# State product and values on 64x64 tiles, scores ahead of skip, the next x mixed ahead of the weighing, residual sums behind both norms

## What was changed

The product of state and q (`from_state`) and that of the weighted scores and values (`numerators`) are cut into blocks of 64 contracted rows by 64 output rows. The state product has 32 matmuls in place of 16. The values have 24 in place of 16: of the four blocks of each head the one whose keys all come after its queries is left out, as its scores are masked to zero. They come in two passes, so that the blocks with keys of the lower and upper half write different banks at a time, and the second pass waits for semaphores that TensorE itself sets in the first one and in the state product. Scores now come ahead of the skip projection, and the state product behind the transposes of k. On VectorE the next x is normalised ahead of the second tile's bias sums, and it is mixed ahead of the weighing of the second tile's scores; skip, silu and weighted keys stand behind the weighing. On GpSimd the sums of the residual (`front_base`) stand behind the norms of both tiles.

```diff
--- before.py
+++ after.py
@@ -35,9 +35,9 @@
     for h in range(2):
         front = kind == "body" or h == 0
         out += [(p, h, 0) for p in ("r", "v", "skip", "kt")]
-        out += [(p, h, 1) for p in ("o", "r", "v", "skip")]
+        out += [(p, h, 1) for p in ("o", "r", "v")]
         out += [(p, h + 1, 0) for p in ("xf", "xa")] if front else []
-        out += [("kt", h, 1)]
+        out += [(p, h, 1) for p in ("skip", "kt")]
         ahead = iter(FRONT)
         for end in HALF_END:
             if end:
@@ -692,6 +692,8 @@
         sc_emptied = [sem(f"sc_emptied{j}") for j in range(2)]
         masked = sem("masked")
         num_filled = sem("num_filled")
+        rows_swapped = sem("rows_swapped")
+        state_applied = sem("state_applied")
         num_emptied = sem("num_emptied")
         state_reset = sem("state_reset")
         cols_ready = sem("cols_ready")
@@ -895,6 +897,8 @@
                     mm = pe.matmul(bank, lhs[1], w[0][:, k, :], start=False, stop=k == nk - 1)
                 mm.then_inc(filled, 1)
 
+            block_of = [slice(0, T // 2), slice(T // 2, T)]
+
             def scores(b, h, c):
 
                 t = slice(c * T, (c + 1) * T)
@@ -925,21 +929,43 @@
                     pe.wait_ge(state_reset, b + 1)
                 pe.wait_ge(num_emptied, t + 1)
                 pe.wait_ge(q_dec_ready, t + 1)
+                settle(pe, pe_settled)
                 for j in range(PAIRS):
-                    for i in range(2):
-                        p = slice(HD * i, HD * (i + 1))
-                        pe.matmul(num_ps[:, i, j * HW:(j + 1) * HW], q_dec[p, j, :], state[p, j, :],
-                                  start=j == 0, stop=False, skip_group_check=True)
+                    for i, t2 in ((0, 0), (1, 1), (0, 1), (1, 0)):
+                        p, q = block_of[i], block_of[t2]
+                        mm = pe.matmul(num_ps[q, i, j * HW:(j + 1) * HW], q_dec[p, j, q], state[p, j, :],
+                                       start=j == 0, stop=False, skip_group_check=True)
+                mm.then_inc(state_applied, 1)
+
+            def weighted_values(c, i, j, keys, queries):
+
+                hd = 2 * j + i
+                p, q = block_of[keys], block_of[queries]
+                return pe.matmul(num_ps[q, i, j * HW:(j + 1) * HW], dec[c][p, i, j, q],
+                                 v_sb[p, hd * HW:(hd + 1) * HW], start=False, stop=True, skip_group_check=True)
 
             def numerators(kind, b, h, c):
 
                 emptied(kind, b, ("v", h, c))
                 for i in range(2):
                     pe.wait_ge(sc_emptied[i], sc_free(b, h, c, 1, i))
-                    for j in range(PAIRS):
-                        hd = 2 * j + i
-                        mm = pe.matmul(num_ps[:, i, j * HW:(j + 1) * HW], dec[c][:, i, j, :],
-                                       v_sb[:, hd * HW:(hd + 1) * HW], start=False, stop=True, skip_group_check=True)
+                settle(pe, pe_settled)
+                for j in range(PAIRS):
+                    weighted_values(c, 0, j, 0, 0)
+                    weighted_values(c, 0, j, 0, 1)
+                    mm = weighted_values(c, 1, j, 1, 1)
+                mm.then_inc(rows_swapped, 1)
+                pe.wait_ge(state_applied, tile_of(b, h, c) + 1)
+                settle(pe, pe_settled)
+                for j in range(2):
+                    weighted_values(c, 1, j, 0, 0)
+                pe.wait_ge(rows_swapped, tile_of(b, h, c) + 1)
+                settle(pe, pe_settled)
+                for j in range(PAIRS):
+                    if j + 2 < PAIRS:
+                        weighted_values(c, 1, j + 2, 0, 0)
+                    weighted_values(c, 1, j, 0, 1)
+                    mm = weighted_values(c, 0, j, 1, 1)
                 mm.then_inc(num_filled, 1)
 
             def state_update(kind, b, h, c):
@@ -1024,12 +1050,12 @@
                             tokens(kind, b, h, c, "o", xa_t[h], wo, KD)
                         tokens(kind, b, h, c, "r", xa_t[h], wr, KD)
                         tokens(kind, b, h, c, "v", xa_t[h], wv, KD)
-                        tokens(kind, b, h, c, "skip", xc, ws, KP)
                         if c == 1 and front:
                             transposes_x(kind, b, h + 1, n + 1)
                         scores(b, h, c)
+                        tokens(kind, b, h, c, "skip", xc, ws, KP)
+                        k_tokens(kind, b, h, c)
                         from_state(b, h, c)
-                        k_tokens(kind, b, h, c)
                         numerators(kind, b, h, c)
                         if not (h == 1 and c == 1):
                             state_update(kind, b, h, c)
@@ -1234,13 +1260,15 @@
         def _(pool):
             TILE_STEPS = 11
 
-            def front_base(kind, n, h):
-
-                pool.wait_ge(xh_ready, n + 1)
+            def base_stored(kind, n):
+
                 if kind != "first":
-
                     for c in range(2):
                         pool.wait_ge(out_stored[c], 16 * n)
+
+            def front_base(kind, n, h):
+
+                pool.wait_ge(xh_ready, n + 1)
                 nc.gpsimd.tensor_tensor(base[h][:], xin[:], xf[:], ALU.add).then_inc(x_used, 1)
                 pool.wait_ge(x_used, n + 1)
                 nc.gpsimd.tensor_tensor(base[h][:], base[h][:], bd_all[:].unsqueeze(1).to_broadcast([T, 2, D]),
@@ -1325,12 +1353,13 @@
                     mask(b, h, 1)
                     gain(b, h, 0)
                     scaled = norm_scale(b, h, 0)
+                    if front:
+                        base_stored(kind, n + 1)
                     norm(b, h, 0, *scaled)
-                    if front:
-                        front_base(kind, n + 1, (h + 1) % 2)
                     gain(b, h, 1)
                     norm(b, h, 1, *norm_scale(b, h, 1))
                     if front:
+                        front_base(kind, n + 1, (h + 1) % 2)
                         front_add(kind, b, h + 1, (h + 1) % 2)
 
             front_first()
@@ -1613,25 +1642,24 @@
                         x_stats(dve, n + 1)
                     for c in range(2):
                         if c == 1:
+                            if front:
+                                x_normalise(kind, n + 1)
                             add_bias(kind, b, h, 1, "o")
                         add_bias(kind, b, h, c, "r")
                         v_copy(kind, b, h, c)
-                        if c == 1 and front:
-                            x_normalise(kind, n + 1)
-                        q_decayed(kind, b, h, c)
-                        skip(kind, b, h, c)
                         if c == 0:
                             weigh_scores(b, h, 0)
-                            silu_r(b, h, 0)
-                            k_weighted(kind, b, h, 0)
-                            gate_skip(b, h, 0)
-                        else:
-                            silu_r(b, h, 1)
-                            weigh_scores(b, h, 1)
-                            k_weighted(kind, b, h, 1)
+                        q_decayed(kind, b, h, c)
+                        if c == 1:
                             if front:
                                 x_low(kind, b, h + 1, n + 1, h2)
                                 mix(kind, b, h + 1, n + 1, h2)
+                            weigh_scores(b, h, 1)
+                        skip(kind, b, h, c)
+                        silu_r(b, h, c)
+                        k_weighted(kind, b, h, c)
+                        if c == 0:
+                            gate_skip(b, h, 0)
                         if c == 0:
                             decay_state(b, h, 0)
                         gate_heads(b, h, c)
```

## The program it belongs to

```python
xn = _layernorm(x, ln_g, ln_b)
x_t = xn @ W_up_l.T + b_up_l
r_t = xn @ W_up_r.T + b_up_r
x_c = silu(_causal_conv_feat(x_t, conv_w, conv_b))
x_skip = x_c @ W_skip.T + b_skip
q, k, v = ...        # from x_c, x_c and x_t, 8 heads of 64
o = sigmoid(x_t @ W_o.T + b_o)
def step(carry, inp):
    ...
    c = fe[:, :, None, None] * c + ie[:, :, None, None] * jnp.einsum('bhd,bhe->bhde', vt, kt)
    n = fe[:, :, None] * n + ie[:, :, None] * kt
    num = jnp.einsum('bhde,bhe->bhd', c, qt)
    den = jnp.maximum(jnp.sum(n * qt, -1, keepdims=True), 1.0)
    return ((c, n, m_t), num / den)
...
out = (_layernorm(o * h, mh_g, mh_b) + x_skip) * silu(r_t)
return out @ W_down.T + b_down + x
# and beside it:
xr = mu_r * x + (1.0 - mu_r) * x_prev;  xk = mu_k * x + (1.0 - mu_k) * x_prev
out = sigmoid(xr @ W_r.T) * (square(relu(xk @ W_k.T)) @ W_v.T)
```

## Baseline

| what | value |
|---|---|
| time, median of three runs | 1626.49 us (1626.31 to 1627.01) |
| the profiled execution's own time, and its span | 1628.76 us, span 1627.0 us |
| TensorE matmul busy | 1594.3 us, 98% of the span |
| TensorE weight load busy (overlaps the matmuls) | 1452.2 us, 89% |
| VectorE busy | 1221.1 us, 75% |
| GpSimd busy | 1016.4 us, 62% |
| ScalarE busy | 759.6 us, 47% |
| share of TensorE in the chain that ended last | 87% |
| granted TensorE clock, mean | 0.994 of full speed |

### Its profile

The page is one execution under the profiler, slowest core; times in us unless marked ns, Lnnn a source line. Parts: engine busy times, 40 slices in busy tenths (PEclk is TensorE's granted clock), DMA queues, the critical chain, the costliest instruction groups (busy, mean ns, idle before and its releaser), DMA issues.

```text
span 1627.0 us, 37011 instructions
## 1 busy us (share of the span) xinstructions
PE 1594.3 (98%) x12793; PEld 1452.2 (89%) x12793; DVE 1221.1 (75%) x2834; ACT 759.6 (47%) x1793; POOL 1016.4 (62%) x1506
## 2 busy tenths in 40 slices
PE   7899999999999999999999999999999999999996
PEld 4789999999999999999999999999899999999995
DVE  4587777787777787777788777778777778777774
ACT  3454355445445445444544435544444544444541
POOL 6275656676666666565666565667565667656565
PEclk9999999999999999999999999999999999999997
DMA  7011112101112101111201112111111110111110
GB/s 243 24 34 50 46 52 52 36 25 52 49 46 52 51 11 52 49 46 52 52 23 39 49 46 52 52 31 31 49 46 51 52 40 22 52 49 46 53 37 18
DMA packets 110283, 77.60 MB, mean 48 GB/s; under 512 B 5776, under 2 KB 106528, under 8 KB 110256
## 3 DMA queue, kind: packets, MB, share of 16 engines
q1 hardware_dynamic: 109392, 76.99, 17.4%
q10 hardware_dynamic: 864, 0.27, 0.1%
HBM read 68.33 MB, written 8.91 MB: 47 GB/s over the span
## 4 chain that ended last, share of the span: by engine, by line
PE 87%; DVE 5%; DMA 1%; issue 1%; ACT 1%; POOL 1%; SPq 0%; POOLq 0%; DVEq 0%; ACTq 0%
PE ring L814 14%; PE ring L816 13%; PE ring L815 13%; PE ring L893 9%; PE ring L895 9%; PE ring L894 9%; PE num_ps L941 5%; PE sc_ps L909 4%; PE num_ps L931 3%; PE ring L918 2%; PE sc_ps L951 2%; PE ring L808 2%; PE ring L962 2%; DVE mixed L1398 1%; PE ring L864 1%
## 5 line engine op out<-in xcount | busy, mean ns | idle before, releaser
L1186 ACT ACTIVATE dec<-dec,cols_aw 128x128 f32<-128x128 f32 x512 | 156.6, 391 | 96.0 <-DMA dec<-row_scratch 95.9
L1262 POOL TENSOR_SCALAR_AFFINE_SELECT dec<-dec 128x1024 f32<-128x1024 f32 x64 | 70.2, 1097 | 180.6 <-ACT dec L1186 180.6
L1268 POOL TENSOR_TENSOR sr<-sr,mhg_all 128x512 f32<-128x512 f32 x64 | 86.4, 1350 | 134.9 <-DVE sk L1515 134.9
L814 PE MATMUL ring<-xc_hi,wk_hi 128*128 128x256 f32 x512 | 146.4, 286 | 0.0
L814 PE MATMUL ring<-xc_hi,wq_hi 128*128 128x256 f32 x512 | 143.8, 281 | 0.0
L816 PE MATMUL ring<-xc_hi,wq_lo 128*128 128x256 f32 x512 | 143.8, 281 | 0.0
L815 PE MATMUL ring<-xc_lo,wq_hi 128*128 128x256 f32 x512 | 143.8, 281 | 0.0
L815 PE MATMUL ring<-xc_lo,wk_hi 128*128 128x256 f32 x512 | 143.8, 281 | 0.0
L816 PE MATMUL ring<-xc_hi,wk_lo 128*128 128x256 f32 x512 | 143.7, 281 | 0.0
L1194 ACT ACTIVATE k_w<-sr 128x512 f32<-128x512 f32 x64 | 39.9, 623 | 204.1 <-DVE sr L1500 204.1
L1254 POOL TENSOR_TENSOR base<-base,xa 128x512 f32<-128x512 f32 x32 | 41.3, 1292 | 132.5 <-DVE xa L1480 132.5
(11 more groups left out here) (264 smaller groups left out, 5573.1 us busy)
## 6 DMA issues: line engine op xcount, KB each, us to landing
dec<-row_scratch SPq DMA_DIRECT2D x128, 256.0 KB, 4.1
g_all<-row_scratch SPq DMA_DIRECT2D x64, 256.0 KB, 4.1
xin<-in_L_attn_x_dram SPq DMA_DIRECT2D x32, 256.0 KB, 2.7
out_dram<-base SPq DMA_DIRECT2D x64, 128.0 KB, 2.2
stage<-in_L_attn_W_v_dram SPq DMA_DIRECT2D x1, 1024.0 KB, 8.1
stage<-in_L_attn_W_o_dram SPq DMA_DIRECT2D x1, 1024.0 KB, 11.3
stage<-in_L_attn_W_q_dram SPq DMA_DIRECT2D x1, 1024.0 KB, 13.5
stage<-in_L_attn_W_k_dram SPq DMA_DIRECT2D x1, 1024.0 KB, 15.7
```

Of the source, the lines that this page charges most:

```text
L814: pe.matmul(dst, w[0], act[0], start=first, stop=False, skip_group_check=True)
L1186: ins = nc.scalar.activation(dec[c][:, j, i, :], dec[c][:, j, i, :], ACT.Exp, scale=-1.0, bias=cols_aw[:, c, hd:hd + 1])
L1262: nc.gpsimd.affine_select(out=d, in_=d, compare_op=ALU.is_ge, fill=0.0, base=0, pattern=[[0, H], [1, T]], channel_multiplier=-1).then_inc( ...
L1268: nc.gpsimd.tensor_tensor(sr[c][:], sr[c][:], mhg_all[:], ALU.mult).then_inc(gain_ready, 1)
```

## Expected

It took TensorE as the bound (busy 1594.3 of 1627.0 us). Per sequence 2 x 1.0 + 0.5 - 0.5 = 2.0 us, times 16 is 32 us off: 1597 us, range 1570 to 1630.

## Measured

Slower: a run takes 2.5% more time than it did.

The changed kernel takes 1668.16 us, the median of 6 runs (1667.28 to 1670.92). The kernel before took 1626.81 us beside it (1626.31 to 1627.67). The ratio is 1.0253, with a 95% interval of 1.0242 to 1.0264: the change makes the kernel slower by 41 us.

What follows compares the result with a forecast made beforehand.

Steps and rivals of the forecast that it cites:

- GpSimd's moved sums have slack and count zero: GpSimd's two residual sums, moved behind both norms: claimed to fit in its slack and add 0 us.
- The prediction's own road to slower: Quarter tiles overlap no more than the state update's (43 ns each), late weighing costs 0.6 us per half: about 1655 us; slower 0.17.
- The gain per tile: State product and values on TensorE: 1.7 us in place of 2.76, 1.0 us less per tile.
- 22 forecast: TensorE's quarter-tile matmuls: about half of the state update's 43 ns, 22 ns each; 56 take 1.2 us.
- 0.5 us for the orderings: On TensorE, three orderings and the wait for the swapped rows: 0.5 us per tile.
- the first tile of each half keeps its gain: First tile of each half: keeps the 1.0 us, since scores ahead of the skip projection leave the weighing time.
- The loss in the second tile: Second tile: weighing behind mixing ends about when, or 0.5 to 1 us after, TensorE reaches the values; 0.5 us left or lost.
- 0.9 was forecast: Second tile of a sequence's first half: TensorE's state update waits some 0.9 us for the weighted keys.
- TensorE's 98%: TensorE sets the time where the change acts: busy 1594.3 of 1627.0 us, its groups following without a gap.

## Review

### Why the prediction was wrong

The prediction was 1597 us, and the kernel took 1668.2.

**The step that failed: "GpSimd's moved sums have slack and count zero".** GpSimd had the slack; VectorE had none at the new place. Behind both norms the two residual sums run while VectorE builds the gate rows of the next half, and VectorE's two small sums there took up to 1.33 and 1.50 us where 0.41 us each stood. This is the main cause of the outcome, and two runs show it. With nothing moved in the kernel before but the two sums and their wait for the output's stores, for which GpSimd never stood still, that kernel went from 1627.4 to 1663.7 us. With the sums' work cut to 8 of 256 columns, the changed kernel fell from 1668.2 to 1639.8 us, while the same cut was worth 2 us in the kernel before.

The delay reaches TensorE because much hangs on these rows: ScalarE's exponentials, behind which it copies the values that VectorE splits for the down projection, and the DMA, decays and mask ahead of the weighing. With the sums' work cut, TensorE's wait for the split fell from 16.5 to 3.4 us, for the weighted keys from 35.5 to 21.2, for the weighed scores from 17.4 to 14.9. The parts don't add up, as each delay hides some of another: putting the whole sums back between the norms of the changed kernel gave 12 us only. In the new order of VectorE the split of the mixed x then begins beside the second sum (68.8 us of VectorE in place of 43.4), and silu beside the last step of GpSimd's norm (86.0 in place of 49.6). The prediction's own road to slower, quarter tiles that don't overlap, was not the one taken.

**The gain per tile was mis-sized.** The state product and the values were to take 1.7 us of TensorE per tile in place of 2.76. They took 2.04, so 0.72 us less and not 1.0. The state product was estimated well (0.58 us, 18 ns a record, 22 forecast). For the values the sum took 24 matmuls for 24 records, and each leaves two, so there were 48, and they took 1.46 us. Counted as 80 records in all, the forecast's own 22 ns and its 0.5 us for the orderings would have given 2.3 us.

**That the first tile of each half keeps its gain did not hold.** In the half read, the state update of the first tile waited 0.84 us for the weighted keys, because silu waits for a tanh that ScalarE does behind the second tile's decays, and silu took 1.24 us beside GpSimd's mask. Waits for weighted keys grew from 2.3 to 35.5 us in all, and 28.7 of these lie in first tiles.

**The loss in the second tile came as forecast in kind.** The late weighing was to end up to 1 us after TensorE reached the values. It held them back by 0.59 us in the half read, and by 17.4 us in 29 waits over the run. The state update behind it, in the first half of a sequence, waited 6.7 us for the weighted keys in 16 waits, 0.4 us each where 0.9 was forecast. With the sums' work left out, weighing ahead of the mixing took the wait for weighed scores away and was worth 8 us (1639.8 to 1631.8 us).

**The tiles had nothing to win on their own.** With only the quarter tiles put into the kernel before, it took 1630.7 us, 0.25% more than before. In the trace of its fastest run, of 1626.2 us, TensorE's busy time fell by 23 us, and 17.9 us of waits for the weighed scores, in all 64 tiles, took most of it. The old values could begin with one weighed bank; the new first pass needs both. The prediction read TensorE's 98% as if every saved matmul were saved time.

What stays open is the split of the last 13 us. Without the sums' work TensorE's busy time is 26.6 us lower and its idle time 38.3 us higher than before. The order costs part of it, as the swap of weighing and mixing shows; the wait for weighted keys (24.2 us after the swap) was not taken away by itself. Nor is the late place free without the work: VectorE's weighing waited 22.5 us for the mask there, and 5.9 us with the small sums between the norms, but that kernel took 1644.1 us, not less than 1639.8, with silu at 71.5 us of VectorE in place of 55.9. So the two are not told apart. The changed program is also longer and loads instructions as it runs (144 packets on that queue, 14 before); the kernel with the tiles alone has the same 144 at 1630.7 us, so this is not the main cause.

### What to carry to other kernels

Before an engine's work is moved into its own slack, look at what the other engine runs in the new stretch: here two sums of 1.3 us each on GpSimd, off the critical path, held up two small operations on VectorE that headed it. When the busiest engine is fed by a second one that is just in time, a cheaper operation on it gives time back only if its inputs come earlier too; read how soon after its operands the operation starts. And count a matmul's records in the trace before its mean time is multiplied.

### What the hardware showed

VectorE's operation did not just run slower beside GpSimd's; it ended 0.28 us after GpSimd's had ended, twice in a row, and 0.26 to 0.28 us after it in all 31 halves of the kernel in which only the sums were moved. Silu, 0.68 us alone, ended 0.54 to 0.55 us after GpSimd's norm step in 31 tiles of the changed kernel with the sums put back. Both come close to the operation's own length less 0.13 us, as if it had begun when GpSimd's ended. A sum over 8 partitions by 256 took 1.50 us beside a GpSimd sum of 1.35 us, and 0.41 to 0.43 us beside one of 8 columns. Operations with two inputs in SBUF were stretched (the row sums, silu, the split of the mixed x). The weighing and the weighted keys, which have one input in PSUM, kept their means of 0.68 and 0.69 us, though GpSimd's norm ran beside both in the half read. GpSimd lost as well: its first sum, begun during VectorE's scan, took 1.67 us in the median and not 1.28.

The Trainium skill says on its page "SBUF — State Buffer", in the section "Who interferes with whom", that a VectorE instruction with two SBUF inputs contends with a GpSimd instruction that reads SBUF, that the lock on the ports they share is exclusive, and that issue order decides which of the two blocks. The trace agrees: the second row sum, begun 0.13 us behind GpSimd's sum, ended 0.28 us after it, at 868.63 us.

Quarter tiles overlap well: the state product took 18 ns a record on 64x64 tiles, and 59 ns on tiles of 64 by 128 (0.58 us for 32 records, 0.94 us for 16).
